# Expert results fetched by a gather per token tile, masks loaded input-first, one fill of the row table

### What is the reference?

```python
def ffn(x):                                    # 32 experts, one weight, 32 masks
    probs = softmax(x @ router_w.T)
    top1_w, top1_idx = max(probs), argmax(probs)
    w = clip(round(weight / 0.5), -1, 1) * scale[:, None]
    for e in range(32):                        # y is kept where top1_idx == e
        out = where(top1_idx == e, (x @ (w * mask[e]).T) * top1_w, out)
    return out
def attn(x):
    store = (x @ Wv) * sigmoid(x @ Wg + bg) * s          # s = sqrt(0.05)
    mem = scan(m = 0.95 * m + store)                     # along the sequence
    return (mem * sigmoid(x @ Wq + bq) * s) @ Wo
x = x + 0.5 * ffn(layernorm(x))
x = x + attn(layernorm(x))
x = x + 0.5 * ffn(layernorm(x))
```

### What was edited?

The scattered row is the bare 256 floats, and one table serves both layers; one fill of it, from a piece of zeroed memory, is issued early among the loads of x. The expert results are stored in plain order by expert, and once all are stored GpSimd gathers them by token with the row numbers it scattered by, 16 gathers a layer; the second layer adds the residual on VectorE afterwards and stores the output by plain DMA. The host lays the masks, weight, router and biases out input-first; the masks land in the place of the expert weights and are multiplied there, a pair at a time, without TensorE. The expert loops are unrolled. The slow path changes likewise.

```diff
...
+        with nc.sbuf_tensor("w_mask", [P, E, KC, D], F32) as w_mask:
+            pass
         w_exp = sb("w_exp", [P, E, KC, D], F32R)
...
+            def load_masks(c):
+                sp.dma_start(w_mask[:, c * CHUNK:(c + 1) * CHUNK], masks_T[:, c * CHUNK:(c + 1) * CHUNK]
+                             ).then_inc(mask_in[c], 16)
...
+            def load_rows(L, c):
+                if c >= 2:
+                    sp.wait_ge(xt_full, XT_EXP[L] + HALF * (c - 1))
+                b = c % 2
                 sp.dma_start(xs[:, b * CHUNK:(b + 1) * CHUNK, :],
-                             xs_tiles[L][:, bass.ds(c * CHUNK, CHUNK), 0:W]).then_inc(xs_in[b], 16)
+                             xs_tiles[:, c * CHUNK:(c + 1) * CHUNK, :]).then_inc(xs_in[b], 16)
+
+            def send_results(L, c):
+                b = c % 2
+                sp.wait_ge(y_out, PAIRS * L + HALF * (c + 1))
+                sp.dma_start(ys_tiles[:, c * CHUNK:(c + 1) * CHUNK, :],
+                             ys[:, b * CHUNK:(b + 1) * CHUNK, :]).then_inc(y_sent[b], 16)
+
+            def experts(L):
+                for c in range(CHUNKS):
+                    if c + 2 < CHUNKS:
+                        load_rows(L, c + 2)
+                    send_results(L, c)
...
+            load_x(0)
+            sp.dma_start(rT[:, :, :], router_T).then_inc(r_in, 16)
+            load_x(1)
+            sp.dma_start(w_nat[:, :, :], weight_T).then_inc(w_in, 16)
+            sp.dma_start(bias_in[:, :], bias).then_inc(b_in, 16)
+            sp.wait_ge(fill_done, 1)
+            for c in range(FILLS):
+                sp.dma_start(xs_fill[:, c], w_mask[:, E - CHUNK:E].rearrange("p e k d -> p (e k d)")).then_inc(filled, 16)
+                if c < 2:
+                    load_x(2 + c)
+            sp.dma_start(scale_b[:, :], scale.partition_broadcast(P)).then_inc(scale_in, 16)
+            for c in range(CHUNKS - 2):
+                load_masks(c)
             sp.wait_ge(scattered, 16 * TILES)
-            load_rows(0, 0, 0)
-            load_rows(0, 1, 1)
...
+            load_rows(0, 0)
+            load_rows(0, 1)
+            sp.wait_ge(filled, 16 * FILLS)
+            load_masks(CHUNKS - 2)
+            load_masks(CHUNKS - 1)
+            sp.dma_start(w_raw, att_w).then_inc(att_in, 16)
+            experts(0)
             rounds(0)
...
+            for u in range(TILES // 2):
+                sp.wait_ge(out_done, 2 * (u + 1))
+                sp.dma_start(out_rows[:, pair(u), :], xt[:, pair(u), :]).then_inc(stored, 16)
+            sp.wait_ge(stored, 16 * (TILES // 2))
...
+            def take_tile(t, done):
+                pool.indirect_dma_start(yt[:, t, :], None, ys_dram,
+                                        bass.IndirectOffsetOnAxis(ap=row[:, t:t + 1], axis=0),
+                                        bounds_check=LAST_ROW, oob_is_err=False).then_inc(done, 16)
...
-            return_results(0)
+            all_sent(0)
             rounds(0)
...
+            take(0)
+            take(1)
             inv_std("A", 0, QA)
+            take(2)
             inv_std("A", 1, QA + 1)
+            take(3)
...
+            all_sent(1)
             rounds(1)
-            return_results(1)
+            for g in range(GROUPS):
+                take(g)
...
+            def build_weights(u):
+                dve.wait_ge(mask_tested, u // HALF + 1)
+                dve.tensor_tensor(w_exp[:, pair(u)].rearrange("p e k o -> p e (k o)"),
+                                  w_mask[:, pair(u)].rearrange("p e k o -> p e (k o)"),
+                                  w_qT[:, :, :].rearrange("p k o -> p (k o)").unsqueeze(1).to_broadcast([P, 2, KC * D]),
                                   ALU.mult).then_inc(w_ready, 1)
...
             def experts(L):
-                low_rows(L, 0, 0)
...
+                low_rows(L, 0)
+                for q in range(PAIRS):
+                    if q + 1 < PAIRS:
+                        low_rows(L, q + 1)
+                    scale_results(L, q)
+                    if L == 0 and AHEAD // 2 + q < PAIRS:
+                        build_weights(AHEAD // 2 + q)
...
+            def add_ffn(L, g, done):
+                dve.wait_ge(half_done, 1 + GROUPS * L)
                 for j in range(J):
                     t = g * J + j
-                    dve.scalar_tensor_tensor(out=xt[:, t, :], in0=xf[:, t, 0:D], scalar=half_w[:, t:t + 1],
-                                             in1=xt[:, t, :], op0=ALU.mult, op1=ALU.add).then_inc(x1_done, 1)
+                    if j % 2 == 0:
+                        dve.wait_ge(taken[t // 2], 2 * 16 * (L + 1))
+                    dve.scalar_tensor_tensor(out=xt[:, t, :], in0=yt[:, t, :], scalar=half_w[:, t:t + 1],
+                                             in1=xt[:, t, :], op0=ALU.mult, op1=ALU.add).then_inc(done, 1)
...
```

More of the change, by code:

```diff
@@ L42, with macaron_block @@
 AHEAD = 16
-def macaron_block(nc, x, wv, wg, bg, wq, bq, wo, weight, scale, masks, router, out):
+FLAG_TURN = 11
+def macaron_block(nc, x, att_w, bias, weight_T, scale, masks_T, router_T, out):
     B, S, D = x.shape
-    E = masks.shape[0]
+    E = masks_T.shape[1]
     TOKENS = B * S
@@ L59, in macaron_block @@
     BP = BODY // 2
+    HALF = CHUNK // 2
     GATE = float(np.float32(np.sqrt(1.0 - DECAY))) ** 2 / 4
     assert D == KC * P and TILES == GROUPS * J and GT == SEQS * S and GT <= 512 and KC == 2
-    assert E % BODY == 0 and J * E <= 128 and GROUPS == 4 and 2 * D <= 512 and AHEAD * 2 == E
+    assert E % BODY == 0 and J * E <= 128 and GROUPS == 4 and 2 * D <= 512
     x_rows = x.rearrange("b s d -> (b s) d").rearrange("(t p) d -> p t d", p=P)
[L65 to L75, removed]
+    xs_dram = nc.dram_tensor("rows_by_expert", (E * P, D), F32, kind="Internal").ap()
+    ys_dram = nc.dram_tensor("results_by_expert", (E * P, D), F32, kind="Internal").ap()
+    xs_tiles = xs_dram.rearrange("(e p) d -> p e d", p=P)
+    ys_tiles = ys_dram.rearrange("(e p) d -> p e d", p=P)
+    out_rows = out.rearrange("b s d -> (b s) d").rearrange("(t p) d -> p t d", p=P)
     LAST_ROW = E * P - 1
-    assert 2 * TILES == E
+    FILLS = E * D // (CHUNK * KC * D)
+    xs_fill = xs_dram.rearrange("(p c n) d -> p c (n d)", p=P, c=FILLS)
+    assert TILES == 2 * BODY
     with ExitStack() as ctx:
@@ L121, in macaron_block @@
         xs_hi, xs_lo = load_hi, load_lo
[L122 removed]
+        mask_one = work[:, 2, 0].rearrange("p (k o) -> p k o", k=KC)
+        x_one, y_one = work[:, 2, 1, 0:D], work[:, 2, 1, D:2 * D]
         xs_one = load[:, 0, 0:KC * P].rearrange("p (k c) -> p k c", k=KC)
         w_one = load[:, 1, 0:KC * D].rearrange("p (k o) -> p k o", k=KC)
[L126 to L129, removed]
+        w_nat = sb("w_nat", [P, KC, D])
         w_qT = sb("w_qT", [P, KC, D])
         scale_b = sb("scale_b", [P, D])
[L132 removed]
         rT = sb("rT", [P, KC, E])
[L134 removed]
+        bias_in = sb("bias_in", [P, 4])
         half_b = sb("half_b", [P, 4])
         ident = sb("ident", [P, P])
[L137 removed]
+        ones_f = sb("ones_f", [P, P])
         below = sb("below", [P, P], BF16)
@@ L202, in macaron_block @@
         xs_in = sems("xs_in0", "xs_in1")
[L203 to L208, removed]
+        y_full, y_out = sems("y_full", "y_out")
+        y_sent = sems("y_sent0", "y_sent1")
+        turns, sp_turns = sems("turns", "sp_turns")
+        taken = sems(*[f"taken{u}" for u in range(TILES // 2)])
+        out_done, stored = sems("out_done", "stored")
         x1_done, x2_done = sems("x1_done", "x2_done")
@@ L212, in macaron_block @@
         ld_done, ld_hi_done, ld_lo_done, o_ready = sems("ld_done", "ld_hi_done", "ld_lo_done", "o_ready")
-        rd = [{s: sem(f"rounds{L}_{s}") for s in ("ids", "cur", "edge", "row", "scat", "row_free", "tile_free", "rows", "mask",
-                                                  "T", "xT", "w", "y", "yread", "yout", "back", "cleared")} for L in range(2)]
+        rd = [{s: sem(f"rounds{L}_{s}") for s in ("cur", "edge", "row", "scat", "row_free", "tile_free", "rows", "mask",
+                                                  "T", "xT", "w", "y", "yout", "back", "taken")} for L in range(2)]
         F, A = [("F", False)] * 2, [("A", True)] * 2
@@ L234, in macaron_block, with pair, sent, row_use @@
         LO_EXP = [lo_before(XT_EXP[L]) for L in range(2)]
-        Y_CREDIT, W_CREDIT, M_CREDIT = 2, 2, 2
         def tiles(g):
             return slice(g * J, (g + 1) * J)
[L240 to L249, removed]
+        def pair(u):
+            return slice(2 * u, 2 * u + 2)
+        def sent(L, n):
+            return 16 * (CHUNKS // 2 * L + n)
+        def row_use(L, q):
+            return 16 * (CHUNKS // 2 * L + q // BP + 1)
         def rounds_needed(eng, L):
@@ L278, in _ @@
[L278 to L292, removed]
@@ L356, in _ @@
-            for b in range(2):
-                sp.wait_ge(returned[b], 16 * E)
+                            sp.dma_start(x_one.unsqueeze(1), xs_tiles[:, bass.ds(e, 1), :]).then_inc(v["rows"], 16)
```

(195 more changed lines are left out.)

291 lines of the change are left out of this document (60 added, 231 removed).

### What does the profiler show before the change?

One profiled execution on the slowest core, in us unless ns is written; L12 is line 12 of the kernel. 1 busy time (PEld: TensorE's weight loads), 2 busy tenths in 40 slices (PEclk: granted clock), 3 DMA queues, 4 the chain that ended last, 5 costly groups with the idle time before them and its releaser, 6 DMA issues. The chain is left out here.

```text
span 269.2 us, 3922 instructions
## 1 busy us (share of the span) xinstructions
PE 176.0 (65%) x1105; PEld 153.3 (57%) x1105; DVE 171.4 (64%) x466; ACT 95.0 (35%) x199; POOL 125.6 (47%) x151
## 2 busy tenths in 40 slices
PE   0389999579896820069989999957930598766000
PEld 0189986379685710048868887856720596655000
DVE  4844458737776880687898889857350299987300
ACT  1564556025556420064646735431400122311000
POOL 2410677107787773121310423641763057888760
PEclk9999999968999995557999999959555569999555
DMA  6999999474888311999993000310444999691110
GB/s 196 317 305 237 353 371 341 154 221 143 283 270 281 131 53 29 332 287 266 293 280 99 0 4 0 117 42 0 177 171 132 340 260 273 202 324 67 46 50 0
DMA packets 44394, 50.11 MB, mean 186 GB/s; under 512 B 3487, under 2 KB 41810, under 8 KB 44376
## 3 DMA queue, kind: packets, MB, share of 16 engines
q1 hardware_dynamic: 39256, 39.36, 50.7%
q0 software_dynamic: 5120, 10.54, 10.6%
HBM read 26.71 MB, written 27.36 MB: 201 GB/s over the span
## 5 line engine op out<-in xcount | busy, mean ns | idle before, releaser
L378 POOL DMA_INDIRECT rows_by_expert<-tok,row x32 | 31.8, 993 | 31.0 <-DMA rows_by_expert<-ones_f 13.7
L1038 PE MATMUL O<-w_exp,load_hi 128*128 (+1 forms) x128 | 38.1, 326 | 10.5 <-DVE load_lo L749 10.3
L543 ACT CAST load_hi<-XT 128x512 fp32r<-128x512 f32 x32 | 18.7, 587 | 67.8 <-PE XT L1024 67.8
L382 POOL DMA_INDIRECT out_x<-tok,ids x32 | 32.4, 1014 | 13.6 <-issue 7.2
L382 POOL DMA_INDIRECT results_by_token<-ys,ids x32 | 32.6, 1020 | 12.0 <-issue 7.1
L375 POOL TENSOR_TENSOR rstd<-var_eps,neg_half 128x4 f32<-128x4 f32 x12 | 12.6, 1047 | 54.3 <-DVE var_eps L641 54.2
L1038 PEld LDWEIGHTS O<-w_exp,load_hi 128*128 128x128 f32 x128 | 26.7, 208 | 14.7 <-issue 8.1
L1038 PE MATMUL O<-w_exp,load_lo 128*128 (+1 forms) x128 | 34.6, 299 | 0.0
L1024 PE MATMUL XT<-ident,xs 128*128 128x128 f32 x128 | 21.6, 300 | 19.1 <-DMA xs<-rows_by_expert 19.0
L749 DVE TENSOR_TENSOR load_lo<-XT,load_hi 128x512 fp32r<-128x512 f32 x32 | 21.9, 686 | 17.5 <-ACT load_hi L543 17.4
L1024 PEld LDWEIGHTS XT<-ident,xs 128*128 128x128 f32 x128 | 16.2, 154 | 20.9 <-DMA xs<-rows_by_expert 20.9
(11 more groups left out here) (142 smaller groups left out, 408.2 us busy)
## 6 DMA issues: line engine op xcount, KB each, us to landing
rows_by_expert<-ones_f SPq DMA_DIRECT2D x8, 1032.0 KB, 15.1
xs<-rows_by_expert SPq DMA_DIRECT2D x16, 516.0 KB, 4.4
mask_raw<-in_L_ffn_expert_masks SPq DMA_DIRECT2D x8, 512.0 KB, 5.0
rows_by_expert<-ones_f SPq DMA_DIRECT2D x4, 1024.0 KB, 15.4
tok<-rows_by_expert SPq DMA_DIRECT2D x4, 1024.0 KB, 7.6
tok<-in_L_attn_x SPq DMA_DIRECT2D x4, 512.0 KB, 5.7
mask_raw<-in_L_ffn_expert_masks SPq DMA_DIRECT2D x2, 1024.0 KB, 15.0
tok<-results_by_token SPq DMA_DIRECT2D x4, 512.0 KB, 5.6
```

Source lines behind the costliest of these rows:

```text
L378: pool.indirect_dma_start(xs_dram[L], bass.IndirectOffsetOnAxis(ap=row[:, t:t + 1], axis=0), tok[:, t, 0:ROW[L]], None, bounds_check=LAST_ ...
L382: pool.indirect_dma_start(result_rows[L], bass.IndirectOffsetOnAxis(ap=ids[:, b:b + 1], axis=0), src, None, bounds_check=TOKENS - 1, oob_i ...
L543: act.copy(xs_hi[:, b, :], XT[b][:, :]).then_inc(xt_out, 1)
L1038: ins = pe.matmul(O[b][:, s * D:(s + 1) * D], part[:, b, (s * KC + k) * P:(s * KC + k + 1) * P], w_exp[:, bass.ds(2 * q + s, 1), k, :].rea ...
```

### How fast was the old version?

| what | value |
|---|---|
| median of 3 runs | 269.95 us |
| span of the profiled execution | 269.2 us |
| PE / DVE / ACT / POOL busy | 176.0 / 171.4 / 95.0 / 125.6 us |
| GpSimd indirect DMA: rows out, results x2 | 31.8, 32.6 and 32.4 us for 32 each |
| DMA moved | 50.11 MB, 186 GB/s over the span |
| table fill, 12 issues of about 1 MB | 15.1 to 15.4 us to landing |
| row load, 16 issues of 516 KB | 4.4 us to landing |

### What did the forecast say?

The prediction took the kernel as a sequence of latencies: first expert stage, attention, second expert stage. First stage and attention net -9 us, second stage +5, shorter rows and no fill wait -2: -6 us, so 264 us, range 254 to 275.

### Did it help?

The kernel now needs 1.8% more time.

The median rose from 269.35 us (268.38 to 271.85) to 274.12 us (272.69 to 274.52, 4 runs): ratio 1.0182, 95% interval 1.0127 to 1.0237. The profiled execution of the kernel after timed 273.77 us and spans 272.0 us.

| stretch | before | after | difference | forecast |
|---|---|---|---|---|
| start to first row transpose, first layer | 54.2 | 56.25 | +2.1 | 0 |
| from there to the first add (109.94; 102.94) | 55.7 | 46.7 | -9.1 | -13 |
| first add to first row transpose, second layer (210.80; 205.27) | 100.9 | 102.3 | +1.5 | +4 - 2 |
| from there to the end of the span | 58.4 | 66.7 | +8.3 | +5 |
| sum | 269.2 | 272.0 | +2.8 | -6 |

What follows compares the result with a forecast made beforehand.

Steps and rivals of the forecast that it cites:

- the price of the expert turns: Expert stages: turns estimated at 34 us in the first layer and 29 us in the second.
- this loss: Second expert stage: the way back no longer overlaps the turns; 63 us against 58.4 before, a loss of 5 us.
- 29 us of turns: Second expert stage: the expert turns take 29 us, then stores and gathers come in sequence.
- The tail: Second layer after the turns: store 3 us, gathers 20.5, landing 3, add 0.8, output store 2.5, end about 4.5.
- 13 us less from the rows to the first add: First expert stage: the first add comes 43 us after the rows, about 13 us earlier than before.
- the store, two gathers and a landing: First layer after the turns: one store about 3 us, two gathers 2.6 us, a landing about 3 us.
- 31 us of VectorE work: First layer turns: 16 pairs at 1.36 us plus 8 weight builds at 1.15 us on VectorE make 31 us.
- Its reason for the gain: First expert stage: it ended in GpSimd's scatters, one every 1.28 us; afterwards no GpSimd work gates the turns.
- forecast 0: Opening: barely moves, since its fill has the same 4 MB and row numbers still come group by group.
- 4 us lost: Attention's first step: wants the third group's 12 gathers, 15.4 us; 4 us taken off the first layer's gain.
- 2 us regained by shorter rows: Second stage: shorter rows and no wait for the fill give back about 2 us.
- The path to slower that the forecast named: Both stages: row loads and result stores hold turns at 42 us, adding 8 and 13 us, about 284 us; slower 0.16.

### Why was the prediction wrong?

The forecast was 264 us, 6 us faster; the kernel took 274.12 us against 269.35, 4.8 us slower.

- **The main cause of the outcome.** In the second layer the way back used to run beside the expert turns: one scatter per expert, with 8 of 32 outstanding when the last turn ended, 17.6 us before the end. Now no gather can start until the last expert's result is stored, and 16 gathers of 1.30 us each then stand alone on the path: 30.8 us from the last result to the end. The turns got 4.9 us shorter (40.8 to 35.9), the tail 13.2 us longer. That part put alone into the old kernel made it 3.0% slower (278.03 against 270.51 us); the whole change made it 1.8% slower. Halving the number of indirect DMAs didn't help, because those that remain moved from beside the work to behind it.
- **The step that failed: the price of the expert turns.** The forecast had seen this loss and made it 5 us; it was 8.3 (58.4 to 66.7 us from the second layer's first rows to the end). Its term "29 us of turns", for which it gives no working, measured 35.9. A row load takes about 5.3 us from the request to the first use, and with two places for rows it is asked for only when the previous rows of its place have been transposed, behind a store in the same queue; TensorE then stood for 2.05, 1.45 and 1.41 us in front of missing rows. With four places for rows the turns took 29.4 us, the kernel 266.23 us. So 29 us is what the turns need when the rows are there, and the forecast left out the time from asking for rows to having them. The tail was priced a little high, 34.3 us against 30.8: the wait for the last store took 4.6 us, not 3, but the output store and the end, 7 us in the forecast, took 2.8 after the last add.
- **First layer: right in sign, off in size, and the reason is not shown.** The forecast was 13 us less from the rows to the first add, measured were 9.1: the turns took 36.9 us, not 34, and the store, two gathers and a landing 9.8, not 8.6. The forecast's 31 us of VectorE work in these turns fit (30.9 us from the first scaled result on, with four places for rows); it left out the 4.7 us from the first transposed rows to that result. Its reason for the gain was that GpSimd's scatters no longer hold up the turns. In the old kernel VectorE did wait 6.9 us for scatters to land. Yet with the gather alone in the first layer of the old kernel the turns grew from 42.9 to 47.8 us and the kernel took 274.42 against 270.20 us; there the stores stood ahead of the mask loads in one queue, and ScalarE waited 7.7 and TensorE 5.6 us for masks, waits that the whole change doesn't have. So the gather in this form doesn't bring the gain without something else of the change, most likely the masks that are loaded ahead and need no transposes. Those alone weren't run, and which part brings how much is open.
- **Opening: forecast 0, measured +2.1 us.** Three things the forecast didn't have add up to it. The first scatter left 3.0 us earlier (25.36; before, it waited for the fill until 28.32). Waits for row numbers then cost about 1.8 us. And the weight builds now read two operands from SBUF and run while GpSimd issues the last four scatters: three of these took 1.96 or 1.97 us in place of 0.97 and one 1.19, 3.2 us in all. With one operand in PSUM all took 0.97 us again, the first rows were transposed at 51.44 in place of 56.25 (54.2 before the change; about 1.6 us of this are row numbers that came in time), and the kernel took 269.95 us. The Trainium skill states the rule (GPSIMD Engine Reference, section 1, Specifications): GpSimd's SBUF interfaces are shared with VectorE, with contention against VectorE instructions that have two SBUF inputs. The trace agrees, with these numbers.
- **Between the layers: the sum right, half of it by luck.** The forecast was 4 us lost because attention's first step would wait for the third group's gathers, and 2 us regained by shorter rows, +2 in sum; measured were +1.5. The loss is there: attention's first transposes start 9.4 us after the first add (112.38), against 6.0 before (115.97). But it comes from the gathers of the first two groups, for which VectorE waited 1.65 and 1.57 us between its adds; the third group's adds follow at 116.39 and wait for nothing. From the first transposes to the second layer's first rows 1.9 us are regained, 0.8 of them between the last scatter and the rows.

The errors are 3.3 us in the second layer, 3.9 in the first, 2.1 in the opening and -0.5 between: 8.8 us, the distance from -6 to the +2.8 us of the spans. The turns alone were 6.9 and 2.9 us longer than forecast, 9.8 us, which is more than the whole gain that was forecast; the other errors nearly cancel. So the side on which the result lies was wrong although the stages that gain and lose were named rightly. The path to slower that the forecast named, turns of 42 us per layer because the DMA engines are full, didn't come: the turns took 36.9 and 35.9, and the ones with four places moved more per second.

### What carries over to other kernels?

Count what is left on the path after the last piece of compute, not how many transfers there are in all: 32 scatters that overlap the work left 17.6 us behind it, 16 gathers that can't start before its end 30.8. Where a ring of two feeds a pipeline, compare the time from asking to having with the work between two asks, and look at what else stands in the same issue queue; here two more places were worth 3%. A change made of several parts should be priced part by part, and each part tried alone: the gather alone cost 3.0% in the second layer and 1.4% in the first, there with its stores in the way of the masks. A part tried alone can make waits that the whole doesn't have, so its trace has to be read before the part is judged.

### What did the runs show of the hardware?

An indirect DMA's issue on GpSimd took 1.95 to 1.97 us in place of 0.97 while VectorE ran 128x1024 multiplications with both inputs in SBUF, about 1.15 us apart (one that was issued 0.9 us after their start took 1.19), and 0.97 us while it ran the same multiplications with one input in PSUM. The eight took 9.17 and 9.14 us, so the PSUM operand cost VectorE nothing. In the kernel before, one such issue took 2.41 us while VectorE ran a 128x2048 subtraction with both inputs in SBUF. Gather and scatter cost GpSimd nearly the same: 1.30 and 1.28 us from issue to issue for 128 rows of 1 KB.
